# An audio tower kernel: running sums packed with tokens on rows, group sums and variance on GpSimd, and a reordered start

### What does this kernel compute?

```python
x: (16, 4, 375)                                  # 16 batches, 4 channels, 375 tokens
for i in range(9):                               # token mixer, dilation 2**i, causal
    x = x + bn_i(relu(conv1d(x, conv_w[i], dilation=2**i) + conv_b[i]))
h = transpose(conv1d(x, out_w) + out_b)          # (16, 375, 64)
u = layernorm(h)                                 # attention: 8 heads of 32
q, k, v = split((layernorm(u) * ln_gamma + ln_beta) @ W_qkv.T)
gate = sigmoid(u @ W_gate.T + b_gate)
attn = softmax(q k^T / sqrt(32))
h = h + u + (einsum('bhij,bhid->bhjd', attn, v) * gate) @ W_final.T + b_final
z = layernorm(h)                                 # 8 experts, binary gate and weights
g = sigmoid(z @ proj_w.T + proj_b) > 0.5         # 8 bits for each token
w = einsum('be,eio->bio', g, weight)
out = h + einsum('bi,bio->bo', sign(z), sign(w)) * scale
```

### What does the change do?

- The expert sum has the identity as weight and the entries as moving side, so tokens are on rows and each token's 128 partial sums lie along its row. ACT copies them to `pk` (125x384). POOL adds the four parts in two additions; in the last step DVE reduces them from PSUM. The product `total`, the copy `copy_sums` and the constant `sums` are gone.
- The variance of the last norm was a DVE reduce and a DVE scalar operation; it is six halving additions and one scalar operation on POOL.
- In step -1 the order is that of new HEAD lists, with q and k first. DVE normalises batch 1 and computes the arguments of LATE[0] after the low parts of batch 0.
- LATE has four groups; the squares of the last two are in step 0, their arguments and roots in steps 1 and 2.
- The four lists have new orders; semaphore counts follow.

```diff
 TENSOR = """
-    score sum score q0 q1 score attend score k0 score score score gate0 score final score k1 attend gate1 score score
-    score v1 attend v2 score red0 red1 score score zT score red2 logit score attend score v0 score red3 tokT score red4
-    score score score red5 score attend attend
+    score score score q0 score q1 score attend score score gate0 score final score k0 k1 score score attend score score
+    v1 score gate1 score v2 red0 score red1 zT score attend logit score attend score v0 red2 red3 score score tokT
+    score red4 red5 score score attend attend
     """.split()
 SCALAR = """
-    sum exp q0 exp q1 exp exp k0 exp exp gate0 exp exp square k1 exp gate1 exp v1 exp exp exp v2 exp zT exp exp exp exp
-    v0 exp exp exp tokT packed exp exp exp sign
+    exp exp q0 exp q1 exp exp exp gate0 exp exp square k0 exp exp k1 exp exp v1 gate1 exp v2 exp exp zT exp exp sign
+    exp exp exp v0 exp tokT exp exp exp packed
     """.split()
 VECTOR = """
-    max max max inverse max prod0 q0 max q1 gate_old max inverse k0 max max max final max inverse variance k1 prod1 max
-    max max max max inverse prod2 max prod3 max index max inverse max prod4 max max prod5 inverse gate_new max max max
+    max max inverse max max max max max q0 q1 gate_old max inverse max prod0 final max max max k0 prod1 k1 max inverse
+    max inverse max max prod2 max max max inverse index max prod3 prod4 max prod5 inverse max gate_new max max
     """.split()
 GPSIMD = """
-    next1 values output values next2 next3 next4 values norm values gather0 gather1 values values gather2
+    values next1 output values norm values next2 values next3 gather0 values gather1 values gather2 next4
     """.split()
-TENSOR_TAIL = "sum attend final red0 zT logit red1 red2 red3 red4 red5".split()
-SCALAR_TAIL = "sum square sign zT packed".split()
-VECTOR_TAIL = "inverse gate_old final variance prod0 norm prod1 prod2 index prod3 prod4 prod5".split()
+FEATURES = ("q0", "q1", "k0", "k1")
+TENSOR_HEAD = [n for n in TENSOR if n in FEATURES] + "v0 v1 v2 gate0 gate1 score score tokT".split()
+SCALAR_HEAD = [n for n in SCALAR if n in FEATURES] + "v0 v1 v2 gate0 gate1 tokT".split()
+VECTOR_HEAD = [n for n in VECTOR if n in FEATURES]
+GPSIMD_HEAD = []
+TENSOR_TAIL = "attend final red0 zT logit red1 red2 red3 red4 red5".split()
+SCALAR_TAIL = "square sign zT packed".split()
+VECTOR_TAIL = "inverse gate_old final prod0 norm prod1 prod2 index prod3 prod4 prod5".split()
 GPSIMD_TAIL = "values gather_old output norm gather0 gather1 gather2".split()
...
         def pack(s, t, ring):
 
             bank = work[:, ring.bank("red0"), :] if s <= B else scores[:, 1 + t, :]
-            return bank[:, TP * t:TP * t + TP]
+            return bank[0:TP, 128 * t:128 * t + 128]
...
-        LATE = ((3, 6), (6, 11), (11, B))
+        LATE = ((3, 6), (6, 11), (11, 14), (14, B))
...
-                        mm = pe.matmul(pack(s, t, ring), entry[0:TP, t, 128 * k:128 * k + 128], ident[0:TP, 0:TP],
+                        mm = pe.matmul(pack(s, t, ring), ident[0:TP, 0:TP], entry[0:TP, t, 128 * k:128 * k + 128],
...
-                def total():
-                    if s < B + 2:
-                        pe.wait_ge(work_act, ring.freed_before("red0"))
-                    o = open_bank("sum")
-                    for t in range(TT):
-                        if s == B + 2:
-                            pe.wait_ge(pack_copied, t + 1)
-                        mm = pe.matmul(o[0:TP, PAIRS * t:PAIRS * t + PAIRS], pk[:, TP * t:TP * t + TP], sums[:],
-                                       start=True, stop=True)
-                    mm.then_inc(work_full, 1)
...
                 def copy_packed():
-                    if s <= B:
-                        act.wait_ge(reduced, TT * (s - 1))
-                        act.activation(pk[:], work[:, ring.bank("red0"), 0:N], ACT.Copy).then_inc(work_act, 1)
-                    else:
-                        for t in range(TT):
-                            act.wait_ge(reduced, TT * (s - 2) + t + 1)
-                            act.activation(pk[:, TP * t:TP * t + TP], pack(s, t, ring), ACT.Copy).then_inc(pack_copied, 1)
+                    if s > B:
+                        return
+                    act.wait_ge(reduced, TT * (s - 1))
+                    geq(act, out_link, 7 * (s - 3) + 1 if s > 2 else 0)
+                    act.activation(pk[:], work[0:TP, ring.bank("red0"), 0:128 * TT], ACT.Copy).then_inc(work_act, 1)
...
-                def copy_sums():
-                    if s == B + 2:
-                        return
-                    act.wait_ge(work_full, ring.filled("sum"))
-                    geq(act, y_ready, s - 3)
-                    act.activation(psums[:].rearrange("p t c -> p (t c)"), work[0:TP, ring.bank("sum"), 0:TT * PAIRS],
-                                   ACT.Copy).then_inc(work_act, 1)
...
-            for b in range(2):
-                for part in range(1, 5):
-                    normalise(dve, b, b, part)
-            dve.wait_ge(sq_done, 1)
-            deviation_args(*LATE[0], 3)
+            for part in range(1, 5):
+                normalise(dve, 0, 0, part)
...
-                def variance():
-                    dve.wait_ge(sq_ready, s)
-                    dve.tensor_reduce(st3[:, 1], q3[:], AX.X, ALU.add).then_inc(var_ready, 1)
-                    dve.wait_ge(var_ready, 2 * (s - 1) + 1)
-                    dve.tensor_scalar(st3[:, 2], st3[:, 1], 1.0 / C, EPS, ALU.mult, ALU.add).then_inc(var_ready, 1)
...
-                    dve.wait_ge(work_full, ring.filled("sum"))
                     dve.wait_ge(stored, 16 * (s - 3))
-                    dve.wait_ge(norm_link, 4 * (s - 3) + 2)
-                    o = work[0:TP, ring.bank("sum"), 0:TT * PAIRS].rearrange("p (t c) -> p t c", c=PAIRS)
+                    dve.wait_ge(norm_link, 11 * (s - 3) + 9)
+                    for t in range(TT):
+                        dve.wait_ge(reduced, TT * (s - 3) + t + 1)
+                        dve.tensor_reduce(psums[:, t], pack(s, t, ring).rearrange("p (c l) -> p c l", l=LOW), AX.X,
+                                          ALU.add).then_inc(last_link, 1)
+                    dve.wait_ge(last_link, 5)
+                    o = psums[:]
...
+                        if s in (1, 2) and k == 4:
+                            dve.wait_ge(sq_done, s + 2)
+                            deviation_args(*LATE[s + 1], s + 4)
...
                 if at(s, -1):
+                    for part in range(1, 5):
+                        normalise(dve, 1, 1, part)
+                    dve.wait_ge(sq_done, 1)
+                    deviation_args(*LATE[0], 3)
                     dve.wait_ge(sq_done, 2)
                     deviation_args(*LATE[1], 4)
                     dve.wait_ge(work_act, ring.freed_before("tokT"))
                     for part in range(1, 5):
                         normalise(dve, 2, 0, part)
-                    dve.wait_ge(sq_done, 3)
-                    deviation_args(*LATE[2], 5)
...
-            square_late(2)
             deviations(*LATE[1], 4)
-            deviations(*LATE[2], 5)
...
-                    k = 4 * (s - 1)
-                    pool.wait_ge(var_ready, 2 * s)
+                    k = 11 * (s - 1)
+                    pool.wait_ge(sq_ready, s)
+                    for j in range(6):
+                        h = C >> (j + 1)
+                        into = q3[:, :, 0:h] if h > 1 else st3[:, 1].unsqueeze(2)
+                        pool.tensor_tensor(into, q3[:, :, 0:h], q3[:, :, h:2 * h], ALU.add).then_inc(norm_link, 1)
+                        pool.wait_ge(norm_link, k + j + 1)
+                    pool.tensor_scalar(st3[:, 2], st3[:, 1], 1.0 / C, EPS, ALU.mult, ALU.add).then_inc(norm_link, 1)
+                    pool.wait_ge(norm_link, k + 7)
...
-                    pool.wait_ge(work_act, ring.freed("sum"))
-                    geq(pool, stored, 16 * (s - 3))
-
-                    k = 5 * (s - 3)
+                    pool.wait_ge(work_act, ring.freed_before("red0"))
+                    k = 7 * (s - 3)
                     even, odd = yy[:, :, :, 0], yy[:, :, :, 1]
                     y3 = yy[:].rearrange("p t c g -> p t (c g)")
+                    quads = pk[:].rearrange("p (n l) -> p n l", l=LOW)
+                    pool.tensor_tensor(pair[:], quads[:, :, 0:2], quads[:, :, 2:4], ALU.add).then_inc(out_link, 1)
+                    pool.wait_ge(out_link, k + 1)
+                    pool.tensor_tensor(psums[:].rearrange("p t c -> p (t c)"), pair[:, :, 0], pair[:, :, 1], ALU.add).then_inc(out_link, 1)
+                    pool.wait_ge(out_link, k + 2)
...
                     elif name == "output":
+                        if s == 0:
+                            square_late(2)
+                            square_late(3)
+                        if s in (1, 2):
+                            deviations(*LATE[s + 1], s + 4)
```

(77 more changed lines are left out.)

17 lines of the change are left out of this document (9 added, 8 removed).

### Where does the old version spend its time?

The page is one execution under the profiler, slowest core; times in us unless marked ns, Lnnn a source line. Parts: engine busy times, 40 slices in busy tenths (PEclk is TensorE's granted clock), DMA queues, the critical chain, the costliest instruction groups (busy, mean ns, idle before and its releaser), DMA issues.

```text
span 399.3 us, 9466 instructions
## 1 busy us (share of the span) xinstructions
PE 364.9 (91%) x3136; PEld 214.8 (54%) x3136; DVE 352.5 (88%) x871; ACT 330.6 (83%) x1046; POOL 263.3 (66%) x428
## 2 busy tenths in 40 slices
PE   8998658989999999999999999999999999998795
PEld 3444324444656565656565656565656565645364
DVE  5679797979999999999999999999999999999443
ACT  2655377999999999999999999999999999987210
POOL 5546794466686868686868686868686464657550
PEclk9999898999999999999999999999999999999999
DMA  7200424235454635354535453545354535341331
GB/s 147 33 1 0 156 78 182 79 106 208 137 186 135 191 134 191 134 170 152 189 135 185 139 184 139 181 137 185 139 183 139 184 139 183 135 137 59 112 130 48
DMA packets 29868, 54.73 MB, mean 137 GB/s; under 512 B 4362, under 2 KB 23130, under 8 KB 29819
## 3 DMA queue, kind: packets, MB, share of 16 engines
q1 hardware_dynamic: 22826, 28.90, 21.5%
q0 software_dynamic: 6912, 25.17, 19.2%
q10 hardware_dynamic: 80, 0.05, 0.0%
HBM read 26.95 MB, written 2.58 MB: 74 GB/s over the span
## 4 chain that ended last, share of the span: by engine, by line
PE 42%; DVE 27%; ACT 20%; POOL 5%; issue 4%; DMA 1%; SPq 1%; POOLq 0%; DVEq 0%; ACTq 0%
DVE mx L1021 16%; ACT probs L790 14%; PE attend L618 6%; PE scores L636 6%; PE work L566 5%; PE work L596 5%; ACT qk L724 5%; DVE entry L961 4%; POOL stat L1078 3%; PE scores L459 2%; PE work L554 2%; PE work L453 2%; PE work L585 2%; PE work L545 2%; PE scores L482 2%
## 5 line engine op out<-in xcount | busy, mean ns | idle before, releaser
L790 ACT ACTIVATE probs<-scores,mx 125x375 f32<-125x375 f32 x384 | 218.7, 587 | 6.6 <-DVE mx L1021 6.4
L1021 DVE TENSOR_REDUCE mx<-scores 125x1 f32<-125x375 f32 x384 | 189.9, 533 | 1.8 <-PE scores L636 1.6
L636 PE MATMUL scores<-stack 128*125 128x375 f16 x384 | 114.3, 340 | 9.4 <-ACT probs L790 8.8
L790 ACT ACTIVATION_READ_ACCUMULATOR probs<-scores,mx 125x1 f32 x384 | 84.6, 220 | 0.0
L1134 POOL DMA_INDIRECT entry<-sign_table,idx x48 | 48.3, 1006 | 51.8 <-DVE idx L970 32.4
L636 PEld LDWEIGHTS scores<-stack 128*125 128x125 f16 x384 | 49.5, 136 | 59.1 <-ACT probs L790 50.4
L618 PE MATMUL attend<-probs,vn 125*32 125x375 f32 x768 | 77.7, 491 | 3.5 <-POOL vn L1107 3.3
L1107 POOL TENSOR_TENSOR vn<-vv,ri 125x128 f32<-125x128 f32 x96 | 46.8, 493 | 46.1 <-DVE ri L1007 39.3
L961 DVE TENSOR_TENSOR entry<-entry,sgn 125x1024 f16<-125x1024 f16 x96 | 69.5, 730 | 5.3 <-DMA entry<-sign_table,idx 5.3
L596 PE MATMUL work<-ident,entry 125*128 125x125 f16 x720 | 52.3, 218 | 2.1 <-DVE entry L961 1.7
L596 PEld LDWEIGHTS work<-ident,entry 125*128 125x128 f16 x720 | 45.0, 98 | 11.4 <-DVE entry L961 7.5
(11 more groups left out here) (156 smaller groups left out, 601.9 us busy)
## 6 DMA issues: line engine op xcount, KB each, us to landing
stack<-qk SPq DMA_DIRECT2D x128, 187.5 KB, 2.3
out<-yo SPq DMA_DIRECT2D x16, 93.8 KB
sign_table<-table SPq DMA_DIRECT2D x1, 1024.0 KB, 4.2
entry<-sign_table,idx POOLq DMA_INDIRECT x48, 5.3
w<-in_w_in SPq DMA_DIRECT2D x2, 256.0 KB, 6.6
cw<-in_conv_w SPq DMA_DIRECT2D x1, 384.0 KB, 4.4
ow<-in_out_w SPq DMA_DIRECT2D x1, 260.0 KB
bits<-in_c_bits SPq DMA_DIRECT2D x1, 128.0 KB
```

What stands on the lines that cost most here:

```text
L636: pe.matmul(scores[0:TP, (24 * b + k) % SB, 0:N], slots[:, 0, i, hg, TP * t:TP * t + TP], slots[:, 1, i, hg, :], start=True, stop=True).th ...
L790: act.activation(probs[:, g % SLOTS, i, :], scores[0:TP, (24 * s + k) % SB, 0:N], ACT.Exp, scale=-1.0, bias=mx[:, g % SLOTS, i:i + 1], acc ...
L1021: dve.tensor_reduce(mx[:, k // 4 % SLOTS, k % 4:k % 4 + 1], scores[0:TP, (24 * s + k) % SB, 0:N], AX.X, ALU.min).then_inc(max_ready, 1)
```

### How fast was the old version?

| what | value |
|---|---|
| time, median of 3 runs | 401.07 us (400.8 to 406.07) |
| the profiled execution's own time | 401.14 us |
| its span | 399.3 us |
| PE busy | 364.9 us, 91% |
| DVE busy | 352.5 us, 88% |
| ACT busy | 330.6 us, 83% |
| POOL busy | 263.3 us, 66% |
| granted TensorE clock, mean | 0.989 |

### Faster or slower?

The kernel now needs 5.3% more time.

The changed kernel takes 423.83 us (median of 4 runs, 421.05 to 425.09) against 401.91 us of the kernel before beside it: ratio 1.0527, 95% interval 1.0476 to 1.0578. It is slower by 5%, and the 394.2 us of the forecast are missed by 30 us.

A forecast was written before the change was run, and what follows sets the result against it. ACT (19.34 us) and DVE (19.33 us of every 20) were taken as full together, ACT the fuller after the change. 401.1 - 4 (steps) - 3 (start) + 0.7 (tail) = 394.8, stated as 394.2 us, range 389.5 to 399.

The forecast's parts named there:

- POOL has room, 17.9 us of 19.8; it fits.: Steady step on POOL: six adds, one scalar operation and two output adds take 3.1 us, giving 17.9 of 19.8 us.
- A step shrinks by about 0.3 us.: Steady loop: ACT loses a 0.25 us copy, DVE's room may close gaps; about 0.3 us in 13 steps, 4 us.
- The start gains 3 us.: Start: low parts end some 3 us earlier and one POOL root leaves; 3 us, steps 1 and 2 returning little.
- The tail grows by 0.7 us.: Tail: last batch's variance chain grows 1.4 us, last sums lose an ACT copy and PE product, about 0.7 us.
- The way to the other side: POOL, in order, 90% full, delivers scaled values late: each step grows 0.4 us, 404 us; slower by over 2%: 0.07.

### Why was the prediction wrong?

**The main cause.** The last norm's variance moved from two DVE instructions to seven dependent ones on POOL. With it alone put back on DVE, and all else of the change kept, the kernel took 402.87 us against 423.83 us. The same seven instructions as mere extra POOL work, off the norm's path, cost 2.1 us (405.01 us). So it is latency, not load. PE's transposes (zT) and ACT's copy of them wait for the normalised values (zsg) that POOL hands on. From the centred values (c) to the end of zsg it is 4.8 us with the variance on DVE, and PE comes 1.45 us later; with the variance on POOL it is 7.0 us, and the 0.8 us that the slack does not cover are the growth of a step, 20.08 to 20.87 us. The value scaling (vn) for the next attend stands behind zsg in POOL's queue, and the later of the two sets the step. To bring only zsg forward (the residual addition moved behind it) left the step at 20.75 to 20.83 us, and to bring only vn forward (with zT and what follows it one tile later) left it at 20.85 us; both together brought it to 20.41 us and the kernel to 411.54 us. What remains of the growth, 0.33 us a step, comes with ACT's wait of 0.39 us for zT.

**"POOL has room, 17.9 us of 19.8; it fits."** This is the step that failed. The price of the nine new instructions was right: 3.1 us, of which the two additions of the output took 0.51 and 0.34 us. POOL is busy 18.6 us in a step of 20.87 us, since other instructions of it became longer (the scaling of c ahead of the second part of zsg took 0.95 us for 0.50, a gather 1.15 us for 1.0). But it asked only whether the work has room in the step, and gave the steady step's norm no latency at all. It took the chain for hidden, since "next" parts lie between the norm and the gathers; the first consumer, though, is PE's zT. Before, zsg was ready 0.85 us ahead of it, and 1.45 us in the new orders with the variance on DVE, so an addition of 2.2 to 2.5 us could not be hidden. The forecast did add 1.4 us for that same chain, but to the tail only.

**"A step shrinks by about 0.3 us."** It grew by 0.81 us at the full clock. With the variance on DVE and ACT's copy gone, the step was 20.08 us against 20.06: taking 0.25 us from ACT gave nothing. DVE was then busy 19.6 us of 20, more than before, as its six products with the gathered rows took 0.78 us each in a step and not 0.73 us. That the gain would have needed both engines relieved is likely from this but not shown; here the relief of DVE is what lengthened the chain.

**"The start gains 3 us."** The mechanism was right as far as the first maximum, 2.5 us earlier. By ACT's first copy of zT it had become a loss of 1.7 us, with the variance on POOL and on DVE alike. PE, done early with the projections, stood over 3 us for the DMA of the queries and keys (the stack), and then the granted clock was 0.50 (1.2 GHz) from 46.3 to 53.1 us; it was so again from 60 to 70.2 us. With the variance on DVE and 12 filler products ahead of the first scores, the clock was 0.50 only from 53.3 to 56.7 us, behind a stretch (50 to 53 us) in which PE was busy 1.25 us of 3, and the first copy came at 81.86 us, not 85.80: 2.25 us earlier than before the change. So the clock took the gain. Of it the first step gave back 0.8 us (20.17 us against 19.36 before). The medians of the whole were 402.87 us without the filler and 400.05 us with it, a difference that is not clear of noise. The Trainium skill, "TensorE: Matmul & The Clock Gate", section "The HAM clock gate (the "warmup" mystery)", has it that the throttled state is the default and activity releases it; these rows agree, the clock staying at 1.00 from 44 to 53 us when the gap is filled, and falling after PE's next pauses.

**"The tail grows by 0.7 us."** The last two steps and the end grew by 6.9 us. In the last step there is little other work to hide the chain: ACT stood 5.8 us for zT (3.5 us before), and POOL did the output of an older batch (to 396.5 us) ahead of the norm, whose c was there at 395.0 us. From c to the root it was 4.15 us against 1.42 before, 2.7 us more and not 1.4. With the variance on DVE the last step took 16.83 us instead of 20.58, and the granted clock there was 1.00 instead of 0.83, so part of the 6.9 us is clock.

**The way to the other side** was named in part: POOL, in order and 90% full, delivers scaled values late and PE and ACT wait. The waiting is what came. The reason given, a full POOL, is not the one: as full with work off the norm's path, it cost 0.19 us a step. Nor were the scaled values alone late, but the normalised ones ahead of them too. Its size was 0.4 us a step, for 404 us; 0.81 us came, besides dips of the clock (two steps of 22.4 us) and the longer end, and slower by over 2% had a chance of 0.07 only.

The Trainium skill, "GPSIMD Engine Reference", section "4.1 Engine selection", names VectorE's `tensor_reduce` for a reduction along the free dimension, and this case agrees: 0.32 us on DVE against six additions of 0.19 to 0.74 us on POOL.

### What carries over to other kernels?

Room on an engine is no licence to move work there: ask how long the moved result may take, from the last input to the first in-order consumer, and read that slack (here 0.85 us) in one step of the steady loop. What the latency has above the slack is added to each step: 2.2 us of latency on 1.45 us of slack gave 0.8 us here. Look also at what queues behind it on the new engine, since a step with two branches shortens only when both do, and a wait that goes away in one list may only have moved. A chain of small dependent instructions does not shrink with its sizes: an addition of 3 elements took 0.19 us on POOL where one of 96 took 0.40, with 0.07 us of wait behind each, so seven tiny ones on POOL outweigh two on DVE. Where a start is made earlier, see what PE does until its next input comes, and read the granted clock of the whole start and not of the first gap alone: here the longer low stretch came 7 us later.

### What did the runs show of the hardware?

- The weight load of the identity in the new product is 125 columns wide and took 146 ns, dips of the clock included, and 138 ns in the kernel with the variance on DVE; that of the entries, 128 wide, 98 ns before. The Trainium skill, "TensorE: Matmul & The Clock Gate", section "Weight-path perf modes — Fast Weight Load (FWL) and DoubleRow", has the fast load on at 128 weights; this agrees. The chain shows little of it: 16 products in 0.93 us instead of 0.88.
- A POOL addition of 192 elements (z) took 0.95 us where DVE multiplied f16 entries beside it, and 0.50 us elsewhere.
- With PE standing 2.3 to 2.5 us in each step (the variance on POOL in the kernel before) the granted clock was 0.83 to 0.92 in most windows of 20 us; in the changed kernel with the variance on DVE, with no such wait in the loop, it was 1.00 in all. Why the changed kernel dips in only two of its steady steps stays open.
